# Causal and full attention: all whole-array matmuls moved between the two score phases of a group

## The edit

For the causal and the full kind, TensorE's order within a group becomes: half 0, `turn_max`, `turn_back` of what was weighed in the group before, in group 3 the turning of the context, the projection and the second product, half 1, `weigh`. ScalarE, VectorE and GpSimd follow with their order; the reading of the weighed products, and with it the normalising of a sequence, comes one group later. VectorE sets `OT` once at the start, since the first `turn_back` has nothing to turn. The differential kind keeps its order. The diff:

```diff
@@ -903,13 +903,15 @@
                 for g in range(NQ):
                     if masked:
                         causal(b * NQ + g, 0, g % 2)
-                    if g == 1:
+                    if g == (1 if diff else 0):
                         root(b + 2)
                     elif g == 2 and diff:
                         head_root(b)
+                    elif g == 1:
+                        next_root(b)
                     if masked:
                         causal(b * NQ + g, 1, g % 2)
-                    if g == 0:
+                    if g == 0 and diff:
                         next_root(b)
                 if full:
                     pool.wait_ge(misc_read, use(b, "y") + 1)
@@ -982,11 +984,13 @@
                     for g in range(NQ):
                         n = b * NQ + g
                         exp(n, 0, g % 2)
-                        products(n)
+                        if diff:
+                            products(n)
                         if g == 3:
                             ctx_turned(use(b, "ctxT"), bank_of["ctxT"])
-                        exp(n, 1, g % 2)
-                        context(n, (g + 3) % NQ, b)
+                        if diff:
+                            exp(n, 1, g % 2)
+                            context(n, (g + 3) % NQ, b)
                         if g == 0:
                             quads(use(b, "QK1"), 1, 1 - p, bank_of["QK1"])
                         elif g == 1:
@@ -997,8 +1001,14 @@
                             x_turned(use(b, "T"), bank_of["T"])
                         else:
                             quads(use(b, "QK0"), 0, p, bank_of["QK0"])
+                        if not diff:
+                            context(n, (g + 2) % NQ, b)
+                            exp(n, 1, g % 2)
+                            products(n)
+            if not diff:
+                context(NSEQ * NQ, 2, None)
             products(NSEQ * NQ)
-            context(NSEQ * NQ, 3, None)
+            context(NSEQ * NQ if diff else NSEQ * NQ + 1, 3, None)
             ctx_turned(NEND, shared[0])
 
         @block.vector
@@ -1028,6 +1038,8 @@
                     last = dve.tensor_scalar(xn[:, t, :], YS[:, b + S0, t, :], rs3[:, t:t + 1], None, ALU.mult)
                 last.then_inc(xn_ready, 1)
 
+            if not diff:
+                dve.memset(OT[:, :], 1.0).then_inc(ot_read, 1)
             stat(0)
             for n in range(2):
                 dve.memset(wqk[n][:, :], 0.0)
@@ -1083,7 +1095,7 @@
                 dve.tensor_tensor(Q2[g % 2][:, :], Q1[q][:, g * SEQ:(g + 1) * SEQ], mbank[:, 0:SEQ], ALU.add).then_inc(mt_read, 1)
 
             def reciprocals(k):
-                dve.wait_ge(o_free, k * NQ + 2)
+                dve.wait_ge(o_free, k * NQ + (2 if diff else 3))
                 dve.reciprocal(rec[:, :, :], O[:, :, :, DV]).then_inc(norm_chain, 1)
 
             def weights(k):
@@ -1140,10 +1152,10 @@
                 dv_ = Dd[:, :, :, :].rearrange("p t h d -> p (t h) d")
                 steps = {(1, 0): (reciprocals, weights), (1, 1): (difference, squares), (2, 0): (square_sums, norm), (2, 1): (context,)}
             elif full:
-                steps = {(1, 0): (reciprocals, context), (1, 1): (norm,), (2, 0): (norm2,)}
+                steps = {(1, 0): (norm,), (1, 1): (norm2,), (2, 0): (reciprocals, context)}
             else:
-                steps = {(1, 0): (reciprocals, context), (1, 1): (norm,)}
-            steps |= {(0, 0): (next_stat,), (0, 1): (stat,)}
+                steps = {(1, 0): (norm,), (2, 0): (reciprocals, context)}
+            steps |= {(0, 0): (next_stat,), (0, 1): (stat,)} if diff else {(0, 0): (stat,), (0, 1): (next_stat,)}
             ahead = {stat: 2, norm: 2, norm2: 2}
 
             dve.wait_ge(misc_full, lead["T"] + 1)
@@ -1165,10 +1177,13 @@
                         with_max(n + 1, (g + 1) % NQ, p if g < NQ - 1 else 1 - p)
                         for step in steps.get((g, 0), ()):
                             step(b + ahead.get(step, 0))
+                        if g == NQ - 1 and not diff:
+                            add_y(b, use(b, "y"), bank_of["y"])
                         top(n + 2, 1, g % 2)
                         for step in steps.get((g, 1), ()):
                             step(b + ahead.get(step, 0))
-                    add_y(b, use(b, "y"), bank_of["y"])
+                    if diff:
+                        add_y(b, use(b, "y"), bank_of["y"])
             for key in sorted(steps):
                 for step in steps[key]:
                     if step not in ahead:
@@ -1244,7 +1259,7 @@
 
             def weigh(n, g, q):
                 pe.wait_ge(p_masked if masked else t_free, n * 2 + 1)
-                pe.wait_ge(o_free, n + 1)
+                pe.wait_ge(o_free, n + (1 if diff else 2))
                 for s in range(TPS):
                     q0 = P if masked and s == 1 else 0
                     for h in range(QUAD // NS):
@@ -1309,11 +1324,15 @@
                             pe.wait_ge(misc_read, use(b, "QK1") + 1)
                         scores(n + 2, 0, g, p)
                         turn_max(n + 1, (g + 1) % 2)
-                        weigh(n, (g - 1) % NQ, p if g else 1 - p)
+                        if diff:
+                            weigh(n, (g - 1) % NQ, p if g else 1 - p)
+                        else:
+                            turn_back(n)
                         if g == 3:
                             turn_ctx(b, use(b, "ctxT"), bank_of["ctxT"])
-                        scores(n + 2, 1, g, p)
-                        turn_back(n)
+                        if diff:
+                            scores(n + 2, 1, g, p)
+                            turn_back(n)
                         if g == 0:
                             project(use(b, "QK1"), 1, bank_of["QK1"])
                         elif g == 1:
@@ -1325,8 +1344,13 @@
                         else:
                             project(use(b, "QK0"), 0, bank_of["QK0"], use(b, "T"))
                             project_out(use(b, "y"), bank_of["y"], use(b, "ctxT"))
+                        if not diff:
+                            scores(n + 2, 1, g, p)
+                            weigh(n, (g - 1) % NQ, p if g else 1 - p)
+            if not diff:
+                turn_back(NSEQ * NQ)
             weigh(NSEQ * NQ, 3, 1)
-            turn_back(NSEQ * NQ)
+            turn_back(NSEQ * NQ if diff else NSEQ * NQ + 1)
             turn_ctx(NSEQ, NEND, shared[0])
             project_out(NEND + 1, shared[1], NEND)
     st.close()
```

## The computation

```python
# causal (L0_attn_b), x: (16, 256, 128), H = 16, hd = 8
q, k, v = [(x @ W.T).reshape(B, S, H, hd).transpose(0, 2, 1, 3) for W in (Wq, Wk, Wv)]
scores = einsum('bhcd,bhsd->bhcs', q, k) / sqrt(hd); masked where key > query
out = softmax(scores) @ v
return out.transpose(0, 2, 1, 3).reshape(B, S, D) @ Wo.T

# full (L1_ffn, its attention part), the same sizes, no mask
h = rmsnorm(X, norm1_w)
q, k, v = h @ wq, h @ wk, h @ wv            # 16 heads of 8
attn = softmax(einsum('bshd,bthd->bhst', q, k) * scale, axis=-1)
X = X + einsum('bhst,bthd->bshd', attn, v).reshape(B, S, d) @ wo
```

## Where the time went without the edit

| what | value |
|---|---|
| time, median of 3 runs | 3030.09 us |
| the profiled execution | 3035.47 us, span 3033.8 us |
| PE, PEld (matmul, weight load) busy | 2522.3 us (83%), 1838.3 us (61%) |
| DVE (VectorE), ACT (ScalarE), POOL (GpSimd) busy | 1820.2 us (60%), 1484.1 us (49%), 1155.2 us (38%) |
| exponential, L956 | mean 918 ns, 1.02 us for 128x1024, 0.81 us for 128x768 |
| row maxima, L1077 (full); L1074 and L1075 (causal) | mean 1226 ns; 425 and 681 ns |
| copy of the turned context, L933 | 0.39 us |
| granted TensorE clock in the causal stage, 840 to 1080 us | 1.00 |
| the same in the full stage, 1560 to 1860 us | 1.00 |
| score phases in 240 us of the causal stage (840 to 1080), row maxima L1074 and L1075 counted | 94.5, so 2.54 us each |
| score phases in 300 us of the full stage (1560 to 1860) | 114, so 2.63 us each |

### Its profile

How to read it: one execution, slowest core, us unless ns; L and a number is a source line. 1 busy time by engine, 2 the same in 40 slices (tenths; PEclk the granted TensorE clock), 3 DMA queues, 4 the chain that set the end, 5 groups by cost and what they waited for, 6 DMA issues and landing times. The chain is left out here.

```text
span 3033.8 us, 70440 instructions
## 1 busy us (share of the span) xinstructions
PE 2522.3 (83%) x22512; PEld 1838.3 (61%) x22512; DVE 1820.2 (60%) x5353; ACT 1484.1 (49%) x3023; POOL 1155.2 (38%) x1876
## 2 busy tenths in 40 slices
PE   1999997899599997894899998795676799997794
PEld 0666664699466765794666665595233466665584
DVE  1666665544656655445666665566676566665565
ACT  0555553366256553473566664142254366663242
POOL 1455553745234435552221212654212212123653
PEclk9999997999799998997899997898777999998797
DMA  7000002122200003222000001123000000001134
GB/s 287 1 0 0 0 0 65 55 65 62 59 0 0 0 0 104 59 72 72 4 1 0 0 0 50 54 77 103 5 0 5 4 1 0 0 0 56 50 81 121
DMA packets 133438, 114.89 MB, mean 38 GB/s; under 512 B 22855, under 2 KB 119637, under 8 KB 131216
## 3 DMA queue, kind: packets, MB, share of 16 engines
q1 hardware_dynamic: 113680, 60.34, 7.7%
q0 software_dynamic: 17280, 34.65, 3.5%
q10 hardware_dynamic: 2304, 17.83, 1.4%
HBM read 58.22 MB, written 56.36 MB: 38 GB/s over the span
## 5 line engine op out<-in xcount | busy, mean ns | idle before, releaser
L956 ACT ACTIVATE A_Pm<-A_t 128x768 f32<-128x768 f32 (+1 forms) x512 | 469.9, 918 | 344.9 <-PE A_t L1224 341.8
L1216 PE MATMUL A_s<-A_K,A_Q 32*128 32x256 f32 (+1 forms) x4224 | 543.0, 374 | 25.5 <-DVE A_padm L1077 12.0
L1224 PE MATMUL A_t<-A_Q,A_K 32*128 32x256 f32 (+1 forms) x4096 | 525.8, 374 | 0.0
L1077 DVE TENSOR_REDUCE A_padm<-A_s 128x4 f32<-128x1024 f32 x264 | 323.6, 1226 | 211.0 <-PE A_s L1216 210.4
L1216 PEld LDWEIGHTS A_s<-A_K,A_Q 32*128 32x128 f32 x4224 | 321.8, 184 | 163.9 <-issue 64.4
L236 POOL DMA_INDIRECT ybuf<-F_yo,F_idx x284 | 297.4, 1047 | 255.6 <-DVE F_yo L454 133.3
L898 POOL TENSOR_SCALAR_AFFINE_SELECT A_Pm<-A_Pm 128x256 f32<-128x256 f32 x512 | 218.2, 451 | 396.2 <-ACT A_Pm L956 396.2
L1224 PEld LDWEIGHTS A_t<-A_Q,A_K 32*128 32x128 f32 x4096 | 349.4, 184 | 6.2
L589 PE MATMUL F_hb<-F_xT,F_wt 128*128 128x128 f32 x2272 | 310.4, 281 | 1.4 <-issue 0.6
L226 POOL DMA_INDIRECT xbuf<-xs,F_dst x256 | 251.8, 984 | 145.4 <-issue 73.2
L1251 PE MATMUL A_ot<-A_Pm,A_V 128*32 128x256 f32 (+3 forms) x3640 | 293.1, 386 | 11.4 <-POOL A_Pm L898 11.3
(11 more groups left out here) (339 smaller groups left out, 4646.9 us busy)
## 6 DMA issues: line engine op xcount, KB each, us to landing
F_xr<-xbuf SPq DMA_DIRECT2D x284, 68.0 KB, 1.9
xbuf<-zero ACTq DMA_DIRECT2D x16, 1088.0 KB, 18.6
xs<-ybuf SPq DMA_DIRECT2D x32, 512.0 KB, 7.0
ybuf<-F_yo,F_idx POOLq DMA_INDIRECT x284
F_WA<-in_L_ffn_ew SPq DMA_DIRECT2D x2, 2048.0 KB, 8.9
F_WA<-in_L_ffn_ew SPq DMA_DIRECT2D x16, 256.0 KB, 5.2
xbuf<-xs,F_dst POOLq DMA_INDIRECT x256, 2.3
F_WA<-in_L_ffn_e_gate SPq DMA_DIRECT2D x2, 1024.0 KB, 5.9
```

The lines of the kernel that those rows point to most:

```text
L956: act.activation(Pm[r][:, j:j + 2, :], tbank[:, :].rearrange("p (j k) -> p j k", j=2)[:, :, 0:PW], ACT.Exp, scale=SCALE).then_inc(t_free, 1)
L1077: last = dve.reduce_max(padm[r][:, :, 2 * h:2 * h + 2, DH].rearrange("p t j -> p j t"), sbank[:, :].rearrange("p (j t k) -> p j t k", j=2, ...
L1216: last = pe.matmul(sbank[:, k * 512 + o:k * 512 + o + nk], Q1[q][r, c + t * P:c + (t + 1) * P], K1[q][r, c:c + nk], start=not masked, stop ...
L1224: last = pe.matmul(tbank[:, k * 512 + t * SEQ:k * 512 + (t + 1) * SEQ - q0], K1[q][r, c + t * P:c + (t + 1) * P], Q2[g % 2][r, q0:SEQ], st ...
```

## Measured

The edit cost 1.3% of the run time.

The changed kernel takes 3069.88 us (median of 7 runs, 3061.71 to 3071.86), the kernel before 3029.1 us (median of 8). The ratio is 1.013 with a 95% interval of 1.0116 to 1.0144, so some 40 us more. Its profiled execution takes 3069.51 us with a span of 3067.8 us; the span before was 3033.8 us.

A forecast was written before the change was run, and what follows sets the result against it. Each score phase was taken as bound by reading maxima and exponential or by TensorE's own work. Causal 13 us and each full stage 7 us made 27 us slower, so 3057 us, range 3020 to 3082 us.

The forecast's parts named there:

- Main cause: Causal and full stages: the gap ahead of half 1 is loaded, the one behind emptied; slower by over 0.2%, chance 0.68.
- Light gaps lose about 0.4 us to waiting: Kernel before, gaps without projection and second product: TensorE waits 0.49 us (full) or 0.30 us (causal) for the exponential.
- The gain behind half 1: Behind half 1 only the weighing is left, so all four phases fall to the bound, saving about 0.55 us a sequence.
- Group 1: Its phase from half 0 to half 1 needs 2.96 us for 2.55 (full), 2.87 us for 2.46 (causal).
- Group 2: Its phase from half 0 to half 1 loses 0.1 to 0.2 us.
- Group 3: Between half 0 and half 1, 0.2 us more turning and a wait for ScalarE's context copy: some 3.3 us.
- The sum: Per sequence +0.8 us causal, +0.45 us full; over 16 sequences 13 us and 7 us per full stage, 27 us.
- The strongest way to the other side: Phases behind half 1 below today's bound, 0.2 us less in each of 192: about 3019 us; chance of faster 0.22.

## Looking back

### Why the prediction was right, and which of its terms were off

Each group of heads has two score phases: half 0, then half 1. Between two score phases lies a gap, in which TensorE does its other work while VectorE reads the maxima and ScalarE the exponential of the scores. The time, 3069.88 us, lies in the range of 3020 to 3082 us; the forecast was slower, by 27 us, and it came out slower by about 40.

**Main cause: right.** The prediction said that a score phase is the longer of two things, the reading of the one pair of score banks or TensorE's own work in that gap, and that the change loads the gap ahead of half 1 and empties the one behind it. That is what happened. With the second product of each group (values, turning of the normed input, output projection) put back behind half 1, together with its readers, and everything else left as changed, the kernel took 3026.55 us instead of 3069.88, slightly under the 3030.89 us of the kernel before measured beside it. Those second products ahead of half 1 are the cost, and TensorE is the engine that feels it: 0.22 us of extra transposes on TensorE alone in each gap ahead of half 1 added 35 us; the same work behind half 1 added nothing. The granted TensorE clock is 1.00 in both kernels, the higher of its two levels (2.4 GHz), from 840 to 1140 and from 1560 to 1860 us, so the phases aren't longer for the clock.

**"Light gaps lose about 0.4 us to waiting": misread.** The 0.49 us and 0.30 us behind this are idle times of the weight loads, and matmuls run through them. In the kernel before, the weighing during the 0.49 us ends, as modelled, at 1654.54 us, and the next scores start at 1654.56; in the causal stage it ends at 954.72 and the mask's matmul starts at 954.76:

```profile
1653.47 1.07 PE L1251 MATMUL A_ot<-A_Pm,A_V 128*32 128x256 f32 x16
1654.56 0.48 PE L1216 MATMUL A_s<-A_K,A_Q 32*128 32x256 f32 x2
```

The changed kernel shows such a wait of 0.41 us ahead of half 1 of group 0; with 0.22 us more work there the phase grew by 0.14 us, so only 0.08 us of it was room. So the 2.55 us that the prediction took for the readers' bound was about TensorE's own work in that gap. The sums start from lengths of phases and not from the waits, so the misreading did them little harm.

**The gain behind half 1 (0.55 us a sequence, all four phases at the bound of 2.46 us causal and 2.55 us full): near in the full stages, too small in the causal one, and not in that way.** It was 0.75 us in the causal stage, 0.47 and 0.48 us in the full ones. Groups 1 and 2 came to 2.37 us causal and 2.46 us full, below that bound; the kernel before already shows these lengths in group 2, ahead of half 1. Group 0 stayed where it was, at 2.55 and 2.65 us, and the last phase of a sequence stopped at 2.65 and 2.73 us. What holds those two above the others no run isolates.

**Group 1 (+0.4 us): right in the full stage, too small in the causal.** It went from 2.53 to 2.99 us in the full stage; the forecast was 2.96. In the causal stage it went from 2.44 to 2.98 us, with 2.87 forecast. Most of that 0.11 us is in the reading: the prediction took the heavy phase of the causal stage as 2.67 us, from one load of the mask to the next, and from scores to scores it was 2.76 us in the kernel before:

```profile
955.08 0.19 PEld L1216 LDWEIGHTS A_s<-A_K,A_Q 32*128 32x128 f32 x2 [0.21 <-issue]
...
957.84 0.19 PEld L1216 LDWEIGHTS A_s<-A_K,A_Q 32*128 32x128 f32 x2 [0.21 <-issue]
```

**Group 2 (+0.2 us causal, +0.1 full): the most mis-sized term.** It grew by 0.38 and 0.28 us. The prediction shows no sum for it. Its own way for group 1, the phase behind half 1 plus 0.2 us for the turned maxima, gives 2.53 + 0.2 = 2.73 us for the full stage from these rows of the kernel before, and 2.74 us was measured:

```profile
1659.77 0.19 PEld L1216 LDWEIGHTS A_s<-A_K,A_Q 32*128 32x128 f32 x2 [0.43 <-DVE A_padm L1077]
...
1661.77 0.36 PEld L1191 LDWEIGHTS A_misc<-ident,A_xn 128*128 128x128 f32 x2
1662.30 0.19 PEld L1216 LDWEIGHTS A_s<-A_K,A_Q 32*128 32x128 f32 x2 [0.17 <-DVE A_padm L1077]
```

Two things make the term too small. The light phase of this group took 2.46 us (2.37 causal) and not the 2.55 us (2.46) of group 1, which is 0.09 us. And the 0.17 us of idle time in the last row, put down to VectorE, looks like a wait that more work would fill. In the changed kernel VectorE has read the maxima at 1651.84 us, 0.33 us ahead of the next scores, and the 0.17 us are still there, now with "issue" beside them, while the matmuls of the turning run on:

```profile
1650.61 1.23 DVE L1089 TENSOR_REDUCE A_padm<-A_s 128x4 f32<-128x1024 f32 x1 [0.85 <-PE A_s L1231]
1650.89 0.73 PEld L1215 LDWEIGHTS A_misc<-A_xT,A_wk 128*128 128x128 f32 x4
1651.65 0.36 PEld L1206 LDWEIGHTS A_misc<-ident,A_xn 128*128 128x128 f32 x2
1651.87 0.38 PE L1206 MATMUL A_misc<-ident,A_xn 128*128 128x128 f32 x2
1652.17 0.19 PEld L1231 LDWEIGHTS A_s<-A_K,A_Q 32*128 32x128 f32 x2 [0.17 <-issue]
```

So it is no slack: it stands where TensorE goes from whole-array matmuls to the 32-row tiles of the scores. The Trainium skill, in "TensorEngine Tiling (Array Packing)", section Key Properties, says that changing the tiling mode drains TensorE. The trace agrees: in the full stage 0.33 us of idle time of the weight loads follow the scores whenever a transpose comes next, with "issue" beside them, while two products that both use the whole array follow each other within 0.03 us.

**Group 3 (some 3.3 us): right in the full stage.** It took 3.29 us there, 0.48 us more than before, with 0.5 forecast. In the causal stage it took 3.20 us for 2.61, so 0.59 us more where 0.75 was forecast. The wait for the copied context was there, and small in the full stage:

```profile
1656.32 0.73 PEld L1215 LDWEIGHTS A_misc<-A_xT,A_wq 128*128 128x128 f32 x4
1657.29 0.52 PEld L1297 LDWEIGHTS A_misc<-A_wo,A_cT 128*128 128x128 f32 x4 [0.24 <-ACT A_cT L935]
```

**The sum.** Forecast were +0.8 us a sequence in the causal stage and +0.45 us in each full one; measured are +0.76, +0.75 and +0.74. That the causal sum fits is in part luck: its costs were 0.16 us larger than forecast and its gain 0.20 us larger. The full stages were under-sized by 0.3 us a sequence, 16 x 2 x 0.3 = 9.6 us: 0.18 us of that is group 2, 0.08 us the gain behind half 1, and the small rest the other groups. Summed over the stages this makes 36 us, and the spans of the two profiled executions differ by 34.0 us.

**The strongest way to the other side** was that phases behind half 1 might run below the bound of the kernel before, and group 3's wait be hidden. The first came half true (0.09 us below the bound taken, in two groups of four, where 0.2 us in each was needed), the second did not.

### What to carry to other kernels

Where TensorE must wait once in every phase for the readers of one buffer, a phase costs the longer of that wait and TensorE's own work. So the sum is least when the work is spread until each gap just covers its wait. Grouping like work together to save a change of array shape (0.17 to 0.33 us without a weight load each here) loses as soon as it fills one gap past that and leaves the other half empty: the matmuls stood idle for some 0.3 to 0.5 us there. Before counting an idle time of the weight loads as room for more work, look at the matmul rows beside it, and at whether the same idle time appears with "issue" where nothing is waited for, and take that part off. When a copy is moved forward in an engine's ordered list, look at every buffer that it overwrites, not only at what it reads.

### What the runs showed that was not expected

- Idle time of the weight loads that is put down to another engine can hold next to no room. Ahead of the second score phase of group 0 the changed kernel shows 0.41 us put down to ScalarE, while the matmuls run until 0.02 us before it; with 0.22 us more work there 0.33 us remained, put down to "issue", and the phase grew by 0.14 us.
- Moving a 0.22 us read of PSUM on ScalarE ahead of two copies made the kernel 24 us slower (3094.01 against 3069.88 us), through a wait of 1.23 us once a sequence on the tile that it writes, with an exponential behind it.
- With only the second products put back, 3026.55 us against a median of 3030.89 us for the kernel before measured beside it, a ratio of 0.9986 (0.9976 to 0.9995): swapping the weighing with the turning back, and doing the projection one gap earlier, is itself free or better.
